# A graph network in five stages on one core: the destination-row gather of the edge filter moved into the second convolution, and a shorter key chain

## The chip, the cores and the metric

The kernel runs on one core of one Trainium2 chip. The metric is the device time of one execution in microseconds, from the first to the last instruction of the core, with what little lies around it. Five engines work on their own instruction streams and meet only at semaphores: PE (TensorE), DVE (VectorE), ACT (ScalarE), POOL (GpSimd) and SP (SyncE). SP issues plain DMAs, POOL issues the indirect ones (gathers and scatters by an index column).

## The reference

100,000 nodes with 128 features, 50,000 edges sorted by destination. Four layers in turn, each with a layer norm and relu ahead and a residual behind it. What matters here is the second convolution of the first layer and the edge filter of the second:

```python
h = jnp.maximum(_layernorm(x, axis=-1), 0.0)
x = x + _L0_gnn_ref(h, ...)          # two mean-aggregating convolutions; gathers x[src], sums by dst
h = jnp.maximum(_layernorm(x, axis=-1), 0.0)
x = x + _L1_gnn_ref(h, edge_attr_20, src, dst, edge_weight, ...)
h = jnp.maximum(_layernorm(x, axis=-1), 0.0)
x = x + _L2_gnn_ref(h, edge_index, edge_weight, ...)
h = jnp.maximum(_layernorm(x, axis=-1), 0.0)
x = x + _L3_gnn_ref(edge_index, h)

def _L1_gnn_ref(x, f_ij, idx_i, idx_j, rcut_ij, ...):
    h = x @ W_in2f.T + b_in2f
    Wij = shifted_softplus(f_ij @ W_f1.T + b_f1)
    Wij = (Wij @ W_f2.T + b_f2) * rcut_ij[:, None]
    x_ij = h[idx_j] * Wij                                      # idx_j = dst: sorted
    agg = jax.ops.segment_sum(x_ij, idx_i, num_segments=n_atoms)   # idx_i = src: in no order
    ...
```

## The kernel before

The program is a chain of passes, each closed by a barrier of all engines and a clearing of its semaphores. In order: constants, plan, first_pass (first convolution), second_pass (second convolution), filter_edges, filter_nodes, linear_pass, last_pass. A plan made on the chip decides between a sorted path and a general one; the passes of the general path (`edge_pass` and `node_pass`, four between second_pass and filter_edges and four at the end) are skipped here, but each still costs its barriers. `@k.only(...)` marks what is skipped.

second_pass works in 196 steps (STEPS) of four tiles of 128 nodes and two blocks of 128 edges. Every engine runs the same numbered rounds, and each stage of a step has a lag: the stage of step i runs in round i + lag. POOL gathers two blocks of source rows per round (L1539, `stage`, eight steps deep, free again when PE has transposed them), SP loads the nodes' rows and the residual and stores the result (`move_rows`, L1227, 256 KB each), PE transposes, multiplies and sums through a one-hot matrix that DVE writes (`write_select`, L1245, "select"), DVE adds the bias to the residual (L1555) and adds that to PE's sum (L1562), which gives `y`. With A = 7 and L = 4, the sum of tile i runs in PE's round i + 11, `y` in DVE's round i + 12, its store in SP's round i + 13.

filter_edges works in 196 pairs of blocks (256 edges). Per pair POOL gathers two blocks of destination rows (L606, `rows`, lag 0) and, 11 rounds later, scatters two blocks of sums with add (L614) into `sums`. A scatter must not be in flight beside the next pair's, since both may add to one row: before each pair's scatter POOL waits until the pair before it has landed (`s_add`). DVE makes row statistics (L633 to L640), the hidden layers, the messages, and for each pair the keys: `same` compares source indices (L671), `dup` finds rows with an equal key earlier in the pair (L675), and the chain L679 to L682 sends duplicates to spare rows; L685 writes the scatter's indices `sidx`, after a wait for the scatter four pairs back. POOL's code is unrolled; the others loop.

## Time and profile before

| | us |
|---|---|
| median of 3 runs | 4840.45 (4839.67 to 4844.76) |
| the profiled execution | 4842.99, its span 4841.2 |
| mean granted TensorE clock | 0.887 |
| busy: PE / DVE / POOL / ACT | 4195.8 / 3929.2 / 3232.8 / 3067.3 |
| second_pass, first gather to last `y` | 897.0 to 1661.3 |
| filter_edges, first gather to last scatter's issue | 1678.5 to 2980.5 |
| indirect DMAs on POOL: L614 / L606 / L1539 | 633.2 / 398.8 / 435.8 busy |

How to read it: the time is the sum of passes that don't overlap, so each pass has a bound of its own and the shares of the whole span say little. A row of the timeline gives start, duration, engine, line, operation, and in brackets how long the engine had been idle before it and what ended that ("issue": nothing that the profile shows). POOL's DMA_INDIRECT is the time in which POOL writes an indirect DMA's descriptors, not the transfer. Starts are us from the span's start.

### The profile page before, as it was taken

The numbers are of one execution on the slowest core, as the hardware profiler recorded it, in microseconds if no ns is written. First come the engines' busy times: TensorE is split into PE (matmuls) and PEld (weight loads), VectorE is DVE, ScalarE is ACT, GpSimd is POOL, SyncE is SP. The second block draws the span as 40 slices with busy tenths as digits, with TensorE's granted clock in tenths as the row PEclk, the third lists the DMA queues.
The fourth block names the chain that finished last, engine by engine and source line by source line (L and its number), as shares of the span: only waits on it lengthen the run. The fifth ranks groups of instructions, "written<-read, shape, count | busy, mean of one in ns | idle before, by whom it ended". The sixth has DMA issues, their size and how long they took to land. (4 is left out here: it accounts for less than half of the span.)

```text
span 4841.2 us, 125232 instructions
## 1 busy us (share of the span) xinstructions
PE 4195.8 (87%) x28688; PEld 3616.5 (75%) x28689; DVE 3929.2 (81%) x13164; ACT 3067.3 (63%) x8460; POOL 3232.8 (67%) x3407
## 2 busy tenths in 40 slices
PE   1899999899999777777777775999969999969998
PEld 1899999799999755666656663666658888858886
DVE  4899999466666588888888884999969999958887
ACT  0899999444444355555555553999955555558886
POOL 1777776466666278888888884444478888657774
PEclk7899999899999877666677666999979999989999
DMA  1677777688888544444444444999958888879997
GB/s 57 196 245 245 245 245 240 172 246 242 243 243 243 151 66 65 64 64 63 65 65 64 64 65 85 299 299 299 298 123 197 196 196 196 191 178 250 249 249 192
DMA packets 1472493, 865.87 MB, mean 179 GB/s; under 512 B 136140, under 2 KB 1415919, under 8 KB 1472343
## 3 DMA queue, kind: packets, MB, share of 16 engines
q1 hardware_dynamic: 1353175, 707.52, 52.9%
q0 software_dynamic: 119168, 156.70, 19.2%
q8 instruction: 52, 0.85, 0.1%
q14 instruction: 98, 0.80, 0.1%
HBM read 525.25 MB, written 338.63 MB: 178 GB/s over the span
## 5 line engine op out<-in xcount | busy, mean ns | idle before, releaser
L1245 DVE TENSOR_TENSOR select<-lane,place 128x1024 f32<-128x1024 f32 x784 | 955.1, 1219 | 22.6 <-PEq L118 14.8
L614 POOL DMA_INDIRECT sums<-summed,sidx x392 | 633.2, 1615 | 147.9 <-issue 117.0
L1539 POOL DMA_INDIRECT stage<-table,src_col x392 | 435.8, 1112 | 300.5 <-PE ps_a L1609 198.7
L1318 POOL DMA_INDIRECT stage<-x,src_col x392 | 445.2, 1136 | 278.0 <-issue 140.3
L1693 POOL DMA_INDIRECT stage<-table,src_col x392 | 496.0, 1265 | 100.6 <-issue 82.6
L606 POOL DMA_INDIRECT rows<-table,dst_col x392 | 398.8, 1017 | 200.8 <-issue 115.8
L729 ACT ACTIVATE h<-rows,shift,rstd 128x128 f32<-128x128 f32 x392 | 171.8, 485 | 548.4 <-DVE shift L646 548.4
L1901 POOL DMA_INDIRECT stage<-table,src_col x392 | 406.6, 1037 | 130.8 <-issue 129.0
L1477 PE MATMUL ps_c<-ring,select 128*128 x3136 | 479.1, 275 | 0.0
L1631 PE MATMUL ps_c<-ring,select 128*128 x3136 | 478.2, 275 | 0.0
L1854 PEld LDWEIGHTS ps_c<-ring,select 128*128 128x128 f32 x3136 | 382.0, 192 | 95.2 <-issue 95.2
L1965 PEld LDWEIGHTS ps_c<-ring,select 128*128 128x128 f32 x3136 | 382.3, 192 | 94.3 <-issue 94.3
L894 POOL TENSOR_TENSOR x<-x,bias 128x512 f32<-128x512 f32 x196 | 257.4, 1313 | 290.2 <-POOLq L58 290.2
L774 PE MATMUL ps_a<-ident,h 128*128 128x128 f32 x392 | 148.3, 387 | 323.9 <-ACT h L729 322.8
L1477 PEld LDWEIGHTS ps_c<-ring,select 128*128 128x128 f32 x3136 | 414.1, 192 | 0.0
L1631 PEld LDWEIGHTS ps_c<-ring,select 128*128 128x128 f32 x3136 | 413.2, 192 | 0.0
L1587 ACT ACTIVATE ring<-ps_sum,share_col 128x128 f32 (+1 forms) x392 | 122.9, 364 | 413.3 <-PE ps_sum L1617 413.3
L1854 PE MATMUL ps_c<-ring,select 128*128 x3136 | 382.9, 275 | 0.4 <-DVE select L1245 0.4
L1965 PE MATMUL ps_c<-ring,select 128*128 x3136 | 383.0, 275 | 0.0
L1562 DVE TENSOR_TENSOR y<-ps_c,res 128x512 f32<-128x512 f32 x196 | 135.6, 692 | 285.5 <-PE ps_c L1631 285.5
L803 PE MATMUL ps_sum<-msg,same 128*128 128x132 f32 x1568 | 349.3, 396 | 17.4 <-DVE msg L694 16.7
L803 PEld LDWEIGHTS ps_sum<-msg,same 128*128 128x128 f32 x1568 | 325.4, 302 | 33.7 <-DVE msg L694 18.1
(237 smaller groups left out, 11990.1 us busy)
## 6 DMA issues: line engine op xcount, KB each, us to landing
table<-y SPq DMA_DIRECT2D x390, 264.0 KB, 5.3
node_x<-table SPq DMA_DIRECT2D x390, 264.0 KB, 4.0
table<-y SPq DMA_DIRECT2D x390, 256.0 KB, 2.7
sums<-zeros SPq DMA_DIRECT2D x195, 264.0 KB
agg<-sums SPq DMA_DIRECT2D x195, 264.0 KB, 5.2
node_x<-x SPq DMA_DIRECT2D x195, 256.0 KB, 3.0
node_x<-table SPq DMA_DIRECT2D x195, 256.0 KB, 3.5
res<-x SPq DMA_DIRECT2D x195, 256.0 KB, 3.1
```

What stands on the lines that cost most here:

```text
L606: pool.indirect_dma_start(out=rows[:, s, q, :], out_offset=None, in_=table, in_offset=bass.IndirectOffsetOnAxis(ap=k.dst_col[:, i * 2 + q: ...
L614: pool.indirect_dma_start(out=sums, out_offset=bass.IndirectOffsetOnAxis(ap=sidx[:, s, q:q + 1], axis=0), in_=summed[:, s, q, :], in_offse ...
L803: last = t.matmul(k.ps_sum[:, s % 2, q * W:(q + 1) * W], same[:, s % 2, c, q * P:(q + 1) * P], msg[:, s % 2, c, :], start=(c == 0), stop=( ...
L1245: return v.tensor_tensor(select[:, slot, :, :], k.lane[:, :].unsqueeze(1).to_broadcast([P, T * B, P]), k.place[:, bass.ds(i * T * B, T * B ...
L1318: pool.indirect_dma_start(out=stage[:, s, q, :], out_offset=None, in_=table, in_offset=bass.IndirectOffsetOnAxis(ap=k.src_col[:, e * B + q ...
L1477: last = t.matmul(where[:, j, :], select[:, s % 4, j * B + q, :], ring[:, bass.ds(places[j * B + q], D)], start=False, stop=(q == B - 1))
L1539: pool.indirect_dma_start(out=stage[:, s, q, :], out_offset=None, in_=table, in_offset=bass.IndirectOffsetOnAxis(ap=k.src_col[:, e * B + q ...
L1631: last = t.matmul(where[:, j, :], select[:, s % 4, j * B + q, :], ring[:, bass.ds(places[j * B + q], D)], start=False, stop=(q == B - 1))
L1693: pool.indirect_dma_start(out=stage[:, s, q, :], out_offset=None, in_=table, in_offset=bass.IndirectOffsetOnAxis(ap=k.src_col[:, e * B + q ...
L1854: last = t.matmul(where[:, j, :], select[:, s % 4, j * B + q, :], ring[:, bass.ds(places[j * B + q], D)], start=False, stop=(q == B - 1 an ...
L1901: pool.indirect_dma_start(out=stage[:, s, q, :], out_offset=None, in_=table, in_offset=bass.IndirectOffsetOnAxis(ap=k.src_col[:, e * B + q ...
L1965: last = t.matmul(where[:, j, :], select[:, s % 4, j * B + q, :], ring[:, bass.ds(places[j * B + q], D)], start=False, stop=(q == B - 1 an ...
```

## The change

filter_edges no longer gathers the first block of each pair itself. A new DRAM table `early` (196 x 128 rows of 128 floats) holds these rows in order of use. second_pass fills it: POOL gathers, in round e + 22 (AFTER), the rows of block 2e from the part of its own output that has landed (`gather_early`), and SP copies them to `early` in round e + 23 (`keep_early`). So that POOL may read these rows, SP counts landed stores in `land` (lag 15), and POOL waits for step e + 7's count. In the filter, SP loads a block of `early` two rounds ahead, and POOL gathers only the second block, also two rounds ahead. For the general path there is a new pass, `early_pass`, skipped here. On DVE the keys' chain is a precomputed `aside` = spare - key, one min-and-multiply, and one add that writes `sidx` (three instructions fewer), the two `dup` reductions no longer wait for each other, and L633 is gone.

```diff
-def filter_edges(k, a, name, table, sums):
+def filter_edges(k, a, name, table, early, sums):
...
     dup, tgt, spares = (sb(x, [P, 2]) for x in ("dup", "tgt", "spares"))
-    junk, idle = sb("junk", [P, PAIR]), sb("idle", [P, 2])
+    junk, aside, idle = sb("junk", [P, 2, PAIR]), sb("aside", [P, BLOCKS]), sb("idle", [P, 2])
     earlier = sb("earlier", [P, 2, PAIR])
...
     s_add = k.lasting_sem(f"{name}_add")
+    s_early = [k.sem(f"{name}_early{s}") for s in range(4)]
     s_krow, s_rbf = [k.sem(f"{name}_krow{s}") for s in range(2)], [k.sem(f"{name}_rbf{s}") for s in range(2)]
...
                     stage(i - n, (s - n) % 4)
-        for i in range(16):
+        for i in range(-4, 16):
             one(i, i % 4)
...
                     sp.dma_start(krow[:, s % 2, :], a["src"][bass.ds(i * PAIR, PAIR)].rearrange("(o n) -> o n", o=1).to_broadcast([P, PAIR])).then_inc(s_krow[s % 2], 16)
-            every_round(sp, ((0, radial), (5, keys)))
...
+            def early_rows(i, s):
+                if known(i, 4):
+                    sp.wait_ge(s_h, i - 3)
+                sp.dma_start(rows[:, s, 0, :], early[bass.ds(i * P, P), :]).then_inc(s_early[s], 16)
+            every_round(sp, ((-2, early_rows), (0, radial), (5, keys)))
...
                     pool.wait_ge(s_h, i - 3)
-                for q in range(2):
-                    pool.indirect_dma_start(out=rows[:, s, q, :], out_offset=None, in_=table,
-                                            in_offset=bass.IndirectOffsetOnAxis(ap=k.dst_col[:, i * 2 + q:i * 2 + q + 1], axis=0)).then_inc(s_got[s], 16)
+                pool.indirect_dma_start(out=rows[:, s, 1, :], out_offset=None, in_=table,
+                                        in_offset=bass.IndirectOffsetOnAxis(ap=k.dst_col[:, i * 2 + 1:i * 2 + 2], axis=0)).then_inc(s_got[s], 16)
...
-            for r in range(pairs + 11):
-                for lag, stage in ((11, scatter), (0, gather)):
+            for r in range(-2, pairs + 11):
+                for lag, stage in ((11, scatter), (-2, gather)):
                     if live(r - lag):
...
             link = Chain(dve, s_chain, 2)
-            klink = Chain(dve, s_link, 8)
+            klink = Chain(dve, s_link, 5)
...
                 link.round(i)
-                dve.wait_ge(s_got[s], uses(i, s, 4, 2))
-                v.tensor_tensor(idle[:, 1:2], k.spare[:, :], k.spare[:, :], ALU.add)
+                dve.wait_ge(s_early[s], uses(i, s, 4, 1))
+                dve.wait_ge(s_got[s], uses(i, s, 4, 1))
                 for q in range(2):
...
                 for q in range(2):
-                    klink(v.tensor_tensor_reduce(out=junk[:, :], in0=same[:, s % 2, q, :], in1=earlier[:, q, :], scale=1.0, scalar=0.0,
-                                                 op0=ALU.mult, op1=ALU.add, accum_out=dup[:, q:q + 1]))
...
-                key = k.add_col[:, bass.ds(i * 2, 2)]
-                klink(v.tensor_scalar(dup[:, :], dup[:, :], 1.0, None, ALU.min))
-                klink(v.tensor_tensor(tgt[:, :], spares[:, :], key, ALU.subtract))
-                klink(v.tensor_tensor(tgt[:, :], tgt[:, :], dup[:, :], ALU.mult))
-                klink(v.tensor_tensor(tgt[:, :], tgt[:, :], key, ALU.add))
+                    v.tensor_tensor_reduce(out=junk[:, q, :], in0=same[:, s % 2, q, :], in1=earlier[:, q, :], scale=1.0, scalar=0.0,
+                                           op0=ALU.mult, op1=ALU.add, accum_out=dup[:, q:q + 1]).then_inc(s_link, 1)
+                klink.k += 2
+                dve.wait_ge(s_link, klink.base + klink.k)
...
+                klink(v.scalar_tensor_tensor(tgt[:, :], dup[:, :], 1.0, aside[:, bass.ds(i * 2, 2)], ALU.min, ALU.mult))
                 if known(i, 4):
                     dve.wait_ge(s_add, 32 * (i - 3))
-                v.tensor_copy(sidx[:, s, :], tgt[:, :]).then_inc(s_keys, 1)
+                v.tensor_tensor(sidx[:, s, :], tgt[:, :], k.add_col[:, bass.ds(i * 2, 2)], ALU.add).then_inc(s_keys, 1)
                 klink.end()
...
             dve.wait_ge(s_filled, 2)
+            for q in range(2):
+                v.tensor_scalar(aside[:, q::2], k.add_col[:, q:BLOCKS:2], -1.0, spares[:, q:q + 1], ALU.mult, ALU.add).then_inc(s_filled, 1)
+            dve.wait_ge(s_filled, 4)
...
-def second_pass(k, a, name, table, out):
+def gather_early(pool, ahead, table, rows, e, s, s_ahead, s_kept):
...
+    if e >= 8:
+        pool.wait_ge(s_kept[s], 16 * (e // 8))
+    pool.indirect_dma_start(out=ahead[:, s, :], out_offset=None, in_=table,
+                            in_offset=bass.IndirectOffsetOnAxis(ap=rows, axis=0)).then_inc(s_ahead[s], 16)
...
+def keep_early(sp, early, ahead, e, s, s_ahead, s_kept):
...
+    sp.wait_ge(s_ahead[s], uses(e, s, 8, 1))
+    sp.dma_start(early[bass.ds(e * P, P), :], ahead[:, s, :]).then_inc(s_kept[s], 16)
...
+def early_pass(k, name, table, early):
...
+    ahead, rounds = k.own("ahead", [P, 8, D]), Rounds(0)
+    s_ahead, s_kept = [k.lasting_sem(f"{name}_ahead{s}") for s in range(8)], [k.sem(f"{name}_kept{s}") for s in range(8)]
...
+    with k.nc.Block() as block:
+        @block.gpsimd
+        @k.only("general")
+        def _(pool):
+            rounds.run_straight(((0, lambda e, s: gather_early(pool, ahead, table, k.dst_col[:, e * B:e * B + 1], e, s, s_ahead, s_kept), STEPS),))
...
+        @block.sync
+        @k.only("general")
+        def _(sp):
+            rounds.run(sp, ((0, lambda e, s: keep_early(sp, early, ahead, e, s, s_ahead, s_kept), STEPS),))
+            for e in range(STEPS - 8, STEPS):
+                sp.wait_ge(s_kept[e % 8], uses(e, e % 8, 8, 1))
...
+def second_pass(k, a, name, table, out, early):
...
     A, L = 7, 4
-    rounds = Rounds(A + L + 2)
+    rounds, AFTER = Rounds(A + L + 2), LEAD + A + L + 5
+    longer = Rounds(AFTER + 1)
     TURNS = STEPS + A
+    assert LEAD >= WINDOW // B
     residual, bias = a["x"], k.B["L0_1"]
     stage, x, res, y = sb("stage", [P, 8, B, D]), sb("node_x", [P, 8, T, D]), sb("res", [P, 8, T, D]), sb("y", [P, 4, T, D])
+    ahead = sb("ahead", [P, 8, D])
     plain_t, h_t = sb("plain_t", [P, 2, B, D]), sb("h_t", [P, 4, T, D])
...
     s_got = [k.lasting_sem(f"{name}_got{s}") for s in range(8)]
+    s_ahead, s_kept = [k.lasting_sem(f"{name}_ahead{s}") for s in range(8)], [k.sem(f"{name}_kept{s}") for s in range(8)]
+    s_landed = k.sem(f"{name}_landed")
     s_x, s_res, s_stored = ([k.sem(f"{name}_{n}{s}") for s in range(c)] for n, c in (("x", 8), ("res", 8), ("stored", 4)))
...
-            rounds.run(sp, ((NODE - 2, load, STEPS), (NODE + L + 2, store, STEPS), (NODE, load_residual, STEPS)))
-            for i in range(STEPS - 4, STEPS):
-                sp.wait_ge(s_stored[i % 4], uses_last(i, i % 4, 4))
+            def land(i, s):
+                sp.wait_ge(s_stored[s % 4], uses_last(i, s % 4, 4))
+                sp.nop().then_inc(s_landed, 1)
...
+            def keep(e, s):
+                keep_early(sp, early, ahead, e, s, s_ahead, s_kept)
...
+            longer.run(sp, ((NODE - 2, load, STEPS), (NODE + L + 2, store, STEPS), (NODE, load_residual, STEPS),
+                            (NODE + L + 4, land, STEPS), (AFTER + 1, keep, STEPS)))
+            for e in range(STEPS - 8, STEPS):
+                sp.wait_ge(s_kept[e % 8], uses(e, e % 8, 8, 1))
...
                                             in_offset=bass.IndirectOffsetOnAxis(ap=k.src_col[:, e * B + q:e * B + q + 1], axis=0)).then_inc(s_got[s], 16)
-            rounds.run_straight(((0, gather, STEPS),))
...
+            def early_rows(e, s):
+                pool.wait_ge(s_landed, min(e + LEAD + 1, STEPS))
+                landed = out[0:min((e + LEAD + 1) * T * P, N), :]
+                gather_early(pool, ahead, landed, k.dst_col[:, e * B:e * B + 1], e, s, s_ahead, s_kept)
...
+            longer.run_straight(((0, gather, STEPS), (AFTER, early_rows, STEPS)))
...
         sums = [nc.dram_tensor(f"sums{n}", [N + SPARES, W], FP32, kind="Internal").ap() for n in range(5)]
+        early = nc.dram_tensor("early", [STEPS * P, D], FP32, kind="Internal").ap()
         k.ps_a, k.ps_b, k.ps_c = (k.ps(f"ps_{c}", [P, 8, P]) for c in "abc")
...
         with k.one_pass():
-            second_pass(k, a, "t1", tables[0], tables[1])
+            second_pass(k, a, "t1", tables[0], tables[1], early)
         with k.one_pass():
...
         with k.one_pass():
-            filter_edges(k, a, "e2", tables[1], sums[2])
+            early_pass(k, "q2", tables[1], early)
...
+        with k.one_pass():
+            filter_edges(k, a, "e2", tables[1], early, sums[2])
         with k.one_pass():
```

## Rows read from the trace of the kernel before

**Rows 1.** Busy by stretch: length; PE, PEld, DVE, ACT, POOL (instructions); PEclk, DMA share, GB/s

```profile
1200.00:1400.00 200.00, 200.00 (x1801) 200.00 (x1800) 127.97 (x160) 82.81 (x212) 120.58 (x106) 1.00 0.85 243
1713.00:2916.00 1203.00, 910.93 (x4105) 733.65 (x4104) 989.58 (x4472) 628.24 (x1864) 976.08 (x740) 0.69 0.44 65
```

**Rows 2.** Timeline of POOL, one pair in the filter's middle

```profile
2201.49 1.63 POOL L614 DMA_INDIRECT sums<-summed,sidx  x1 [0.30 <-issue]
2203.43 1.59 POOL L614 DMA_INDIRECT sums<-summed,sidx  x1 [0.30 <-issue]
2205.32 1.01 POOL L606 DMA_INDIRECT rows<-table,dst_col  x1 [0.30 <-issue]
2206.64 0.98 POOL L606 DMA_INDIRECT rows<-table,dst_col  x1 [0.30 <-issue]
2207.93 1.69 POOL L614 DMA_INDIRECT sums<-summed,sidx  x1 [0.30 <-issue]
```

**Rows 3.** Timeline of POOL, the filter's last pairs, where no gathers are left

```profile
2936.71 1.55 POOL L614 DMA_INDIRECT sums<-summed,sidx  x1 [0.30 <-issue]
2940.87 1.65 POOL L614 DMA_INDIRECT sums<-summed,sidx  x1 [2.61 <-DMA sums<-summed,sidx]
...
2977.05 1.55 POOL L614 DMA_INDIRECT sums<-summed,sidx  x1 [2.48 <-DMA sums<-summed,sidx]
```

**Rows 4.** Timeline of DVE, index writes that waited for a scatter's landing

```profile
2206.87 0.17 DVE L685 CAST sidx<-tgt 128x2 int32<-128x2 f32 x1 [0.27 <-DMA sums<-summed,sidx]
...
2940.21 0.17 DVE L685 CAST sidx<-tgt 128x2 int32<-128x2 f32 x1 [1.66 <-DMA sums<-summed,sidx]
```

**Rows 5.** Timeline of DVE, first filter rounds with keys: the index writes

```profile
1702.99 0.31 DVE L685 CAST sidx<-tgt 128x2 int32<-128x2 f32 x1
...
1735.65 0.17 DVE L685 CAST sidx<-tgt 128x2 int32<-128x2 f32 x1
```

**Rows 6.** Timeline of DVE, ends of one round's key chain, and one L633

```profile
2205.84 0.17 DVE L679 TENSOR_SCALAR dup<-dup 128x2 f32<-128x2 f32 x1
...
2206.44 0.16 DVE L682 TENSOR_TENSOR tgt<-tgt,add_col 128x2 f32<-128x2 f32 x1
...
2210.52 0.16 DVE L633 TENSOR_TENSOR idle<-spare 128x1 f32<-128x1 f32 x1 [1.28 <-DMA rows<-table,dst_col]
```

**Rows 7.** Timeline of DVE and POOL, one round of second_pass

```profile
1301.44 1.22 DVE L1245 TENSOR_TENSOR select<-lane,place 128x1024 f32<-128x1024 f32 x1
...
1302.16 1.30 POOL L1539 DMA_INDIRECT stage<-table,src_col  x1 [1.23 <-PE ps_a L1609]
...
1303.77 0.94 POOL L1539 DMA_INDIRECT stage<-table,src_col  x1 [0.30 <-issue]
```

**Rows 8.** Timeline of last_pass, a gather's issue that began ahead of the select

```profile
4500.67 0.95 POOL L1901 DMA_INDIRECT stage<-table,src_col  x1 [0.30 <-issue]
4500.93 1.22 DVE L1245 TENSOR_TENSOR select<-lane,place 128x1024 f32<-128x1024 f32 x1
```

**Rows 9.** DMA over 3200 to 3400, in filter_nodes

```profile
DMA packets 117856, 59.75 MB, mean 299 GB/s; under 512 B 3569, under 2 KB 117856, under 8 KB 117856
```

**Rows 10.** DMA issues: what, queue, count, KB each, median us from issue to landing

```profile
table<-y SPq DMA_DIRECT2D x390, 256.0 KB, 2.7
...
stage<-table,src_col POOLq DMA_INDIRECT x1176, 4.1
rows<-table,dst_col POOLq DMA_INDIRECT x392, 2.6
```

**Rows 11.** Timeline across two borders: four skipped passes between, and none

```profile
1660.58 0.69 DVE L1562 TENSOR_TENSOR y<-ps_c,res 128x512 f32<-128x512 f32 x1 [1.39 <-PE ps_c L1631]
1677.79 0.91 SPq L587 DMA_DIRECT2D rbf<-edge_attr  x2
...
3531.12 0.69 DVE L928 TENSOR_TENSOR y<-ps_c,x 128x512 f32<-128x512 f32 x1
...
3536.84 2.04 SPq L1227 DMA_DIRECT2D node_x<-table  x4
```

## The prediction

> **What bounds the kernel now.** I read the busy times by stretch first, then POOL's timeline in the filter and at its end, then DVE's waits there, then one round of second_pass. A pair's four indirect DMAs are 740 instructions in 1203 us of the filter, so 185 pairs at 6.50 us each [rows 1]. POOL's timeline shows where they go: two scatters of 1.63 and 1.59, two gathers of 1.01 and 0.98, and an idle 0.30 ahead of each that nothing releases, 6.4 in this pair [rows 2]. POOL waits for nobody there; it issues without a break. DVE is busy 989.58/185 = 5.35 us per pair [rows 1]; in the filter's first rounds with keys, with buffers full, it made six rounds in 32.66 us, 5.44 each [rows 5]. So POOL bounds the filter, DVE follows 1.1 us behind. PE is busy 4.92 us per pair at a granted clock of 0.69 [rows 1] and kept up with those rounds of 5.44.
>
> But a second bound stands close behind POOL: the wait for the previous pair's scatters to land. In the filter's end, where no gathers are left, POOL idles 2.61 and 2.48 us between a pair's second scatter and the next pair's first, ended by the landing; from 2940.87 to 2977.05 are six pairs, 6.03 us each [rows 3]. In the middle that gap holds two gathers, 2205.02 to 2207.93 = 2.91 us [rows 2]: only 0.3 to 0.4 more than the landing takes. The landing is hidden today by the very gather that goes.
>
> second_pass is bound by PE: busy 200 of 200 us at clock 1.00 [rows 1]. It gathers twice per round, 106 in 200 us, so a round is 3.77 us; of it POOL idles 1.23, released by PE [rows 1, 7].
>
> **The filter's rounds.** One gather goes: 1.01 + 0.30 = 1.31 us of POOL's time per pair. What is late next is the landing. Its time has two bounds. From the end's rows the whole round is 6.03 [rows 3]. From the middle: DVE's index write waits for the same semaphore; it began at 2206.87, which is 1.85 us behind the second scatter's end at 2205.02 [rows 2, 4]; in the end it began at 2940.21, 1.95 behind 2938.26, and POOL started 0.66 later, at 2940.87 [rows 3, 4]. So gap = 1.85 + 0.66 = 2.51 and round = 1.63 + 0.30 + 1.59 + 2.51 = 6.03. Both give 6.03, which I take. For the range: down to 5.90 if the landing is 0.1 quicker with one gather fewer behind it, up to 6.20 if the load of `early` and DVE's work stretch it. The gain is 0.47 us x 185 = 87 us, not 1.31 x 185 = 242.
>
> The remaining gather takes 1.3 us of the 2.5 us gap and costs nothing. Its wait for `h` of the pair four back now falls due one round behind ACT instead of three. DVE's write waits for the landing T; `h` follows T by some 3.4 us by the order of DVE's and ACT's work (messages, soften, hidden, scale, then two activations), while POOL reaches the gather at T + 0.66 + 3.52 + 0.30 = 4.5; behind it a further 0.9 us of gap is free. So 2 us of cover.
>
> A page would make the landing longer: the Trainium skill, "DMA: Bandwidth & Descriptors", § Anatomy of one DMA — SWDGE (gpsimd) path, fits 2.0 us plus bytes over 436e3 per DMA, 2.16 us for these 67.6 KB. It would turn the round into 6.34 and the gain into 30 us. The trace's landing, 1.85 and 1.95 behind the descriptors' end, is shorter.
>
> **DVE's part.** The chain's first to last of four small instructions spans 2205.84 to 2206.60, 0.76 us; one instruction at 0.2 remains, and L633 (0.16) goes [rows 6]. With the two reductions no longer in turn, DVE's round falls from 5.44 to about 4.7. Against 6.03 that is hidden: worth nothing in the steady rounds. It counts only in the fill, in the three rounds with keys ahead of the first scatter (2 us), where also the first pairs wait for one gather instead of two (about 3 us): 5 us, 0 to 8. The two instructions that fill `aside` cost under 1 us once.
>
> **SP and DMA in the filter.** SP loads 64 KB of `early` where POOL gathered 64 KB: the same bytes, at a DMA share of 0.44 [rows 1]. The load is two rounds ahead, 12 us, against 2.6 us for a gather's landing [rows 10]. Nothing.
>
> **second_pass, the steady rounds.** POOL gets a third issue. Issues cost 0.94 alone. But one that begins while DVE's select runs does not go on until the select ends: at 1302.16 it began inside the select of 1301.44 to 1302.66, took 1.30, and ended 0.80 behind it [rows 7]; one that began 0.26 us ahead of a select took 0.95, unhindered, though the select ran over most of it [rows 8]. So only the start is caught. Three issues are 3 x (0.94 + 0.30) = 3.72 us, and of a round of 3.77 us the select takes 1.22: with free starts 1.24 apart one of the three is nearly always caught. That need not cost a full 0.36, because the pattern locks: an issue caught by the select ends 0.80 behind it, the next begin at 1.10 and 2.34 behind the select's end, the following select begins at 3.77 - 1.22 = 2.55, and the third next, at 3.58, is caught again. A whole turn is 3.77, PE's own round; the margin is 0.2 us at the start that must come ahead of the select. Above that the bytes per round grow from 896 to 1024 KB, 243 GB/s to about 278; filter_nodes moves 299 [rows 1, 9]. I take 0.03 us per round for missed locks and the fuller DMAs, 5 us over 175 rounds; bounds 0 and 0.11 (20 us).
>
> The Trainium skill speaks otherwise of the lock: "SBUF — State Buffer", § Who interferes with whom, says that a `tensor_tensor` with both inputs in SBUF disturbs only GpSimd's reads, and infers that descriptor writing is free of it. The select is such an instruction and the 1.30 us issue contradicts that. By the page the third issue would cost nothing at all here.
>
> **The new waits in second_pass.** POOL waits for the count of landed stores; behind it in POOL's stream stand the next steps' source gathers, and PE waits for those. The count for round r comes in SP's round r - 1, behind the store of tile r - 14, whose `y` is made in DVE's round r - 2, right behind PE's sums of round r - 3. The next gather, of step r + 1, follows within 3 us and lands 4.1 us later [rows 10], in PE's round r - 1; PE wants it in round r + 2. Two rounds, 7.5 us, are left, so the waits are covered. SP's `keep` waits for a gather issued two rounds, 7.5 us, after the count it answers, against about 5.5 us; should it be late, it would hold up SP's next loads, which are four rounds early.
>
> **The tail of second_pass.** The last seven early gathers wait for the last store. It lands 2.7 us behind its issue, at about 1664 [rows 10, 11]. Then seven issues at 1.25 us = 8.8, 2.6 for the last landing (its issue is within it, so 1.25 comes off), 0.5 for SP's issue and 2.7 for its landing: 13 us (10 to 16) with nothing beside it, since every other engine stands at the barrier.
>
> **The passes' borders.** From the last `y` to the next pass's first load are 17.21 us with four skipped passes between, and 5.72 with none [rows 11]: 2.9 us for each skipped pass. `early_pass` adds one: 3 us. The border of 5.72 also clears filter_nodes' 26 semaphores, so one costs 0.2 at most; thirteen more, 0 to 2.6: I take 1 us.
>
> **Sum.** -87 - 5 + 5 + 13 + 3 + 1 = -70 us, against the profiled execution's 4842.99: 4773. The median of the runs is 2.5 lower, so I predict 4770.5.
>
> **Rivals.**
> (A) The forecast: the landing takes the gather's place. 0.69.
> (B) POOL becomes second_pass's bound, because the caught start is not absorbed: 1.30 + 0.30 + 0.94 + 0.30 + 0.94 + 0.30 = 4.08 us instead of 3.77, 54 us over 175 rounds in place of my 5. Time 4770.5 + 49 = 4820. For it: three issues and one catch are more than a round. Against: the locked turn above. 0.12.
> (C) The gather comes off in full, because the landing is quicker in the steady state than at the end; the round falls to 6.50 - 1.31 = 5.19, and the time to 4770.5 - 155 = 4615. The rows of the wait speak against it. 0.03.
> (D) The other side: second_pass loses the lock in every round, that is, the start that should come ahead of the select falls just inside it, and each turn pays a whole select, 3.77 + 1.22 = 4.99 us, 214 us. Time 4770.5 + 209 = 4980. Place: POOL's third issue, seen as PE waiting for `stage` at L1604. It makes the kernel slower from 0.43 us per round on (75/175), a round of 4.20. Against it: a longer round gives more margin, 0.2 us already. Chance 0.05 with milder forms.
> (E) The landing lengthens once it stands alone, to a round of 6.35: gain 28 us, and with the costs of 22 and the fill's 5 the time is 4829.5. This is also the result by the page's fit. 0.11.
>
> **Range and chances.** A's bounds: 5.90 us a round, 8 in the fill, cheap second_pass give 4735; 6.20 and 20 us in second_pass give 4817. The range 4740 to 4820 holds most of A and half of B. About 0.2% (10 us) is what a measurement can tell from none. Faster by more: A, B, C and half of E, 0.89; within: 0.05, from E; slower: D and the worst of E, 0.06.
>
> **What would show it.** In the filter: L614's idle of about 2.5 us ended by its own DMA at each pair, 6.03 us per pair, L685 waiting about 1.2 us every round, L606 never waited for. In second_pass: POOL without the 1.23 us idle, three issues per round, one of them near 1.6 us long, PE still at 200 of 200. Between: L606's first issue some 17 us behind where second_pass's `y` ended before. Wrong it would be if the pair went below 5.9 or above 6.2, or if PE began to wait for `stage`.

## The result and the profile after

| us | before | after |
|---|---|---|
| median of the runs | 4840.1 (4839.67 to 4844.76) | 4807.02 (4802.77 to 4813.57) |
| the profiled execution, its span | 4842.99, 4841.2 | 4802.77, 4801.0 |
| second_pass, last `y` | 1660.6 | 1700.5 |
| filter_edges, first to last scatter | 1713.8 to 2978.9 | 1770.6 to 2948.7 |
| last scatter to the end | 1862.3 | 1852.3 |

The ratio is 0.9932, 95% interval 0.9916 to 0.9948: a gain of 33 us where 70 were forecast. The same kernel once more, at another time (below), took 4784.91, ratio 0.9893 (0.9878 to 0.9908): 54 us. The direction held and 4807 lies within the range; the size did not hold.

The stretches of [rows 1] in the profile of after (length; PE, PEld, DVE, ACT, POOL; PEclk, DMA share, GB/s):

```profile
1200.00:1400.00 200.00, 194.72 (x1701) 189.75 (x1699) 121.42 (x151) 78.68 (x200) 154.59 (x150) 1.00 0.91 262
1000.00:1600.00 600.00, 582.73 (x5102) 569.39 (x5101) 364.88 (x450) 236.48 (x600) 463.74 (x447) 1.00 0.90 261
1771.00:2948.00 1177.00, 889.20 (x4192) 718.27 (x4190) 901.26 (x3804) 633.18 (x1887) 835.70 (x574) 0.72 0.45 67
```

second_pass now makes 447 issues, 149 rounds, in 600 us: 4.03 us a round instead of 3.77. PE is no longer busy throughout, and among its waits is the one that the forecast named as a sign of being wrong, PE's wait for `stage` (us in all from 1000 to 1600, times, longest):

```profile
PE ps_b L1665 <- DMA stage<-table,src_col: 7.1, 7, 1.5
```

The filter's share fell as meant. POOL and DVE in the filter's middle, against [rows 2, 4]:

```profile
2205.77 1.70 POOL L619 DMA_INDIRECT sums<-summed,sidx  x1 [0.99 <-DMA sums<-summed,sidx]
2207.77 1.55 POOL L619 DMA_INDIRECT sums<-summed,sidx  x1 [0.30 <-issue]
2209.63 1.01 POOL L611 DMA_INDIRECT rows<-table,dst_col  x1 [0.30 <-issue]
2211.90 1.70 POOL L619 DMA_INDIRECT sums<-summed,sidx  x1 [1.25 <-DMA sums<-summed,sidx]
...
2211.16 0.16 DVE L688 TENSOR_TENSOR sidx<-tgt,add_col 128x2 int32<-128x2 f32 x1 [1.14 <-DMA sums<-summed,sidx]
```

The second scatter's issue ends at 2209.32; DVE's index write starts 1.84 behind, POOL's next scatter 2.58 behind. In [rows 3] the same gap, with no gather in it, was 2.61 and 2.48. The gather sits inside it and costs nothing; the landing sets the pair.

A round and a half of second_pass on POOL and DVE, against [rows 7]:

```profile
1302.13 0.94 POOL L1494 DMA_INDIRECT ahead<-table,dst_col  x1 [0.30 <-issue]
1303.38 1.57 POOL L1594 DMA_INDIRECT stage<-table,src_col  x1 [0.30 <-PE ps_a L1670]
1305.26 0.94 POOL L1594 DMA_INDIRECT stage<-table,src_col  x1 [0.30 <-issue]
1306.51 0.94 POOL L1494 DMA_INDIRECT ahead<-table,dst_col  x1 [0.30 <-issue]
1307.76 0.98 POOL L1594 DMA_INDIRECT stage<-table,src_col  x1 [0.30 <-issue]
...
1302.92 1.22 DVE L1251 TENSOR_TENSOR select<-lane,place 128x1024 f32<-128x1024 f32 x1
...
1306.70 1.22 DVE L1251 TENSOR_TENSOR select<-lane,place 128x1024 f32<-128x1024 f32 x1
```

POOL idles only its 0.30 between issues. The issue of 1303.38 began 0.46 into the select and ended 0.81 behind it: 0.63 us lost. The one of 1307.76 began 1.06 in, also ended 0.82 behind it, and lost 0.04: this is the locked turn of the forecast. Both kinds occur. Of 473 issues from 960 to 1600, 131 began during the select and ended 0.80 to 0.85 behind it (mean 1.24 us). 29 more began in `res<-res,bias`, which starts 0.08 ahead of the select's end; 13 of them ended 0.82 behind it (1.26 to 1.48 us) and 16, all within its first 0.03 us, were not held. 120 began in `y<-ps_c,res`, which reads PSUM, and 193 with none of the three running, and these took 0.93 to 0.96.

### The profile page after: what moved, and what is told of

Same layout as the page of the kernel before. It is cut to its first block and busy times, and to the rows that moved or that the text cites. A ratio compares the mean times of both kernels' runs of the same rounds, so it can differ in the third digit from the quotient of the medians.

```text
span 4801.0 us, 125663 instructions
## 1 busy us (share of the span) xinstructions
PE 4167.0 (87%) x28688; PEld 3586.0 (75%) x28689; DVE 3813.0 (79%) x12382; ACT 3061.4 (64%) x8460; POOL 3213.8 (67%) x3407
## 5 line engine op out<-in xcount | busy, mean ns | idle before, releaser
L619 POOL DMA_INDIRECT sums<-summed,sidx x392 | 617.1, 1574 | 285.6 <-DMA sums<-summed,sidx 223.0
L1754 POOL DMA_INDIRECT stage<-table,src_col x392 | 496.1, 1266 | 100.3 <-issue 75.5
L1594 POOL DMA_INDIRECT stage<-table,src_col x392 | 397.3, 1013 | 152.8 <-issue 145.8
L1962 POOL DMA_INDIRECT stage<-table,src_col x392 | 399.8, 1020 | 130.8 <-issue 126.2
L809 PE MATMUL ps_sum<-msg,same 128*128 128x132 f32 x1568 | 336.5, 385 | 16.3 <-DVE msg L697 15.1
L809 PEld LDWEIGHTS ps_sum<-msg,same 128*128 128x128 f32 x1568 | 311.0, 290 | 33.1 <-DVE msg L697 16.4
L780 PEld LDWEIGHTS ps_a<-ident,h 128*128 128x128 f32 x392 | 69.1, 176 | 340.0 <-issue 206.0
```

The lines of the kernel that those rows point to most:

```text
L619: pool.indirect_dma_start(out=sums, out_offset=bass.IndirectOffsetOnAxis(ap=sidx[:, s, q:q + 1], axis=0), in_=summed[:, s, q, :], in_offse ...
L809: last = t.matmul(k.ps_sum[:, s % 2, q * W:(q + 1) * W], same[:, s % 2, c, q * P:(q + 1) * P], msg[:, s % 2, c, :], start=(c == 0), stop=( ...
L1594: pool.indirect_dma_start(out=stage[:, s, q, :], out_offset=None, in_=table, in_offset=bass.IndirectOffsetOnAxis(ap=k.src_col[:, e * B + q ...
L1754: pool.indirect_dma_start(out=stage[:, s, q, :], out_offset=None, in_=table, in_offset=bass.IndirectOffsetOnAxis(ap=k.src_col[:, e * B + q ...
L1962: pool.indirect_dma_start(out=stage[:, s, q, :], out_offset=None, in_=table, in_offset=bass.IndirectOffsetOnAxis(ap=k.src_col[:, e * B + q ...
```

## The experiments

Three readings of second_pass's lost time stood against each other. Theory 1: issues of POOL caught by DVE's select. Theory 2: SP held by the new wait in `keep`, since in after's 600 us SP waits there and no longer for `y`:

```profile
SPq L1501 <- DMA ahead<-table,dst_col: 189.6, 106, 4.6
SPq L1233 <- DVE y L1623: 19.2, 24, 1.7
```

That is 190 us of waiting in 600. Theory 3: the bytes, 14% more a round.

**The filter's part alone.**

```diff
-                sp.dma_start(rows[:, s, 0, :], early[bass.ds(i * P, P), :])...
+                sp.dma_start(rows[:, s, 0, :], table[bass.ds(i * P, P), :])...
-            longer.run_straight(((0, gather, STEPS), (AFTER, early_rows, STEPS)))
+            rounds.run_straight(((0, gather, STEPS),))
```

All else that the change added to second_pass, and `early_pass`, are out as well.

> The filter's part of the change alone: second_pass is that of the kernel before (no third gather, no keep, no land), early_pass is out, and the filter loads 128 consecutive rows of its table where the changed kernel loads `early` (so these rows are not the edges' rows; the output differs by that). All theories share the filter's term: a pair takes 6.03 us instead of 6.50, first to last scatter about 1178 us instead of 1265, and second_pass ends as before, at about 1661. Time 4840 - 87 = 4753, 4745 to 4760. If the filter owed part of its gain or loss to what second_pass does beside it, the time would lie outside.

Measured 4740.26 (ratio 0.9793, 0.9777 to 0.9809), first to last scatter 1170.7, second_pass's last `y` at 1662.9. The filter's gain is real. The changed kernel is 67 us slower (4807 - 4740); between the two profiles, 62 apart, 38 of them are second_pass, 17 its tail and the border, and 7 the filter itself, whose code differs in the source of one load. The time lies 5 us below the range expected, for that shorter filter. (The result is not the reference's: the rows loaded are other ones.)

**Half a select.** It writes four of the eight one-hot matrices, leaves the others out of the sums, and takes 0.64 us.

```diff
-                write_select(v, k, select, i, s % 4).then_inc(s_select, 1)
+                write_half(v, k, select, i, s % 4).then_inc(s_select, 1)
...
+    return v.tensor_tensor(select[:, slot, 0:4, :], k.lane[:, :].unsqueeze(1).to_broadcast([P, 4, P]),
+                           k.place[:, bass.ds(i * T * B, 4)].unsqueeze(2).to_broadcast([P, 4, P]), ALU.is_equal)
```

> The changed kernel, but in second_pass DVE writes only the first four of the eight one-hot matrices of a step (0.64 us instead of 1.22; the rest stay zero, so those sums are left out). Theory 1 (an issue of POOL that begins inside the select waits for its end, and three issues plus these waits are longer than PE's round): the catches get shorter and rarer, the round of second_pass falls from 4.0 us to about 3.8, its last y comes at about 1662 to 1670 instead of 1700, time about 4775. Theory 2 (SP, held by its copy of the early rows until they have landed, brings loads and stores late) and theory 3 (the 128 KB more per round): the round stays at 4.0 us, time about 4807.

Measured 4759.08 (0.9832, 0.9816 to 0.9848). From 1000 to 1600:

```profile
1000.00:1600.00 600.00, 599.93 (x5394) 599.70 (x5393) 301.20 (x477) 249.05 (x635) 454.81 (x475) 1.00 0.98 277
```

PE is the bound again, at 277 GB/s and a DMA share of 0.98, with the third issue and `keep` in place; the last `y` is at 1663.3 and the time 16 us below what theory 1 was expected to give, since the round went all the way back to 3.78. (This profile is of the slowest of its four executions, 4775.76; what it has above the median does not lie in second_pass.) So the bytes were not it (theory 3 falls), and the select was.

**`keep` three rounds later.**

```diff
-    longer = Rounds(AFTER + 1)
+    longer = Rounds(AFTER + 4)
...
-                            (NODE + L + 4, land, STEPS), (AFTER + 1, keep, STEPS)))
+                            (NODE + L + 4, land, STEPS), (AFTER + 4, keep, STEPS)))
```

> The changed kernel with SP's copy to `early` three rounds later (lag 26 instead of 23), so that SP does not have to wait for the early gather's landing. Theory 2 (SP's hold is what PE pays for): SP's 190 us of waiting for `ahead` in 600 us go, the round falls to about 3.8 us, time about 4775. Theory 1: SP's wait goes but the round stays at 4.0 us, since POOL is as busy as before; the tail grows by some us; time 4805 to 4812. Theory 3: as theory 1.

Measured 4794.22 (0.9907, 0.989 to 0.9923), but not through second_pass, whose last `y` stays at 1698.7:

```profile
1000.00:1600.00 600.00, 583.89 (x5113) 570.63 (x5112) 366.02 (x452) 239.62 (x604) 464.07 (x447) 1.00 0.92 263
```

447 issues again, while SP's wait for `ahead` is gone. Theory 2 falls: SP's wait was slack. Of the 11 us between the two profiles 10 lie in the filter, 1168.0 instead of 1178.1, with the same code. The kernels with this filter code took 1167 to 1171 us from first to last scatter in the four profiles taken on one chip at one time (the filter alone, half a select, this one and the next), and 1175 to 1181 in three profiles on two other chips. Whether the chip or the hour makes this was not separated; a difference of 10 us in the filter says nothing of an edit elsewhere.

**The select in eight pieces**, in the whole computation:

```diff
-                write_select(v, k, select, i, s % 4).then_inc(s_select, 1)
+                write_columns(v, k, select, i, s % 4).then_inc(s_select, 1)
...
+    for n in range(T * B):
+        made = v.tensor_scalar(select[:, slot, n, :], k.lane[:, :], k.place[:, bass.ds(i * T * B + n, 1)], None, ALU.is_equal)
```

> The changed kernel, whole, but in second_pass the select is eight tensor_scalar instructions of 128 columns (one per one-hot matrix, its place as a scalar) instead of one tensor_tensor of 1024. Theory 1: no issue can be caught for longer than one such instruction, about 0.15 to 0.2 us, if they catch at all; the round falls to 3.8 us, time about 4775, so it beats both kernels. DVE pays about 0.3 us per round more, which it has. If the eight instructions hold POOL through one after the other, the round stays at 4.0 or more. Theories 2 and 3: 4807.

Measured 4754.31 (0.9826, 0.9809 to 0.9842), better than both kernels and 21 us below the expectation.

```profile
1000.00:1600.00 600.00, 600.00 (x5397) 600.00 (x5396) 459.56 (x1590) 249.23 (x636) 455.16 (x476) 1.00 0.97 277
```

```profile
1299.36 0.94 POOL L1501 DMA_INDIRECT ahead<-table,dst_col  x1 [0.30 <-issue]
1300.61 1.07 POOL L1601 DMA_INDIRECT stage<-table,src_col  x1 [0.30 <-issue]
1301.98 0.94 POOL L1601 DMA_INDIRECT stage<-table,src_col  x1 [0.30 <-issue]
1303.23 0.94 POOL L1501 DMA_INDIRECT ahead<-table,dst_col  x1 [0.30 <-issue]
...
1303.19 1.74 DVE L1258 TENSOR_SCALAR select<-lane,place 128x128 f32<-128x128 f32 x8
```

DVE works longer on the select (1.74 for 1.22 us), and the issue of 1303.23, begun inside it, takes 0.94. second_pass's last `y` is at 1662.7. Two issues of 503 from 960 to 1600 took 1.67, ending 0.82 behind a `res<-res,bias` that began 0.17 after they did; no other took more than 1.08. Theory 1 is shown from two sides: with the whole select the last `y` of the changed kernel came at 1683 to 1701 in four profiles, with half a select or eight pieces at 1662 to 1664 in five. Of the 53 us against the changed kernel, 38 are second_pass and 11 the filter, whose code is the same.

**The same edit on the kernel before.**

```diff
-                write_select(v, k, select, i, s % 4).then_inc(s_select, 1)
+                write_columns(v, k, select, i, s % 4).then_inc(s_select, 1)
```

> The kernel before with only the select of second_pass in eight column instructions. Theory 1: PE bounds second_pass there (200 of 200 us busy), POOL has 1.23 us of idle, so catches cost nothing and the time stays at 4840, within 5. If the column form were faster by itself, the 50 us that the same edit took off the changed kernel would show here too.

Measured 4838.48 (0.9994, 0.9984 to 1.0003). Before, 169 of 343 issues began in the select too, 1.32 us each, one a round. With two issues a round POOL had 1.23 us to spare; with three it has 0.05. The catch is old, only its price is new.

**No gather in the filter at all**, both blocks loaded by SP.

```diff
+                sp.dma_start(rows[:, s, 1, :], table[bass.ds(i * P, P), :]).then_inc(s_early[s], 16)
...
-                for lag, stage in ((11, scatter), (-2, gather)):
+                for lag, stage in ((11, scatter),):
```

> The changed kernel, but POOL gathers nothing in the filter: SP loads both blocks of a pair, the second from consecutive rows of the table (they are not the edges' rows; the output differs by that). If the landing of the scatters bounds the pair, the gather that is left is free and the pair stays at 5.9 to 6.03 us, the time within 15 of 4807. If POOL's own issues bound it, the pair falls by 1.3 to 1.55 us, the time by 250.

Measured 4806.8 (0.9923, 0.9903 to 0.9943), first to last scatter 1193.8:

```profile
2204.46 1.55 POOL L614 DMA_INDIRECT sums<-summed,sidx  x1 [0.30 <-issue]
2208.63 1.55 POOL L614 DMA_INDIRECT sums<-summed,sidx  x1 [2.62 <-DMA sums<-summed,sidx]
```

The gap stays 2.6 with nothing in it, so the remaining gather takes no time from the pair. No version of this pair goes below about 5.95 us on average while the landing is waited for. Without the gather the pair is even a little longer, 6.11 against 6.03 over the whole filter (1193.8 us against 1178.1), above what was expected, and no run says why; the time is that of the changed kernel only because second_pass ended at 1683.5 in this profile and not at 1700.5.

**The key chain alone**, on the kernel before; both block gathers stay in the filter.

```diff
-            klink = Chain(dve, s_link, 8)
+            klink = Chain(dve, s_link, 5)
...
+                klink(v.scalar_tensor_tensor(tgt[:, :], dup[:, :], 1.0, aside[:, bass.ds(i * 2, 2)], ALU.min, ALU.mult))
...
-                v.tensor_tensor(idle[:, 1:2], k.spare[:, :], k.spare[:, :], ALU.add)
```

> The kernel before with only DVE's part of the change: the shorter key chain, the two reductions without a wait between, L633 gone; both gathers stay in the filter. The prediction's step: DVE is hidden behind POOL, so a pair stays at 6.50 us and the time at 4840, within 4. Rival: DVE's 0.7 us per round do count where its index write or its statistics hold up POOL; then 4840 minus something up to 100.

Measured 4897.12 (1.0109, 1.0092 to 1.0126): 55 us slower, a clear miss. Two places hold it. The filter's first to last scatter took 1290.3 instead of 1265.1, and last_pass, whose code nobody touched, 556.7 instead of 524.9. POOL's rows in the filter (1780 to 2940), first of before, then of this kernel; then last_pass in the same order:

```profile
L614 POOL DMA_INDIRECT sums<-summed,sidx x358 | 578.9, 1617 | 115.9 <-issue 108.2 <-DMA sums<-summed,sidx 7.7
L606 POOL DMA_INDIRECT rows<-table,dst_col x350 | 357.8, 1022 | 106.7 <-issue 104.2 <-DMA sums<-summed,sidx 1.8 <-ACT h L729 0.6
...
L1901 POOL DMA_INDIRECT stage<-table,src_col x358 | 371.6, 1038 | 109.2 <-issue 108.6 <-ACT ring L1934 0.6
```

```profile
L614 POOL DMA_INDIRECT sums<-summed,sidx x350 | 580.5, 1659 | 106.7 <-issue 106.7
L606 POOL DMA_INDIRECT rows<-table,dst_col x350 | 366.9, 1048 | 106.6 <-issue 100.8 <-DMA sums<-summed,sidx 5.8
...
L1901 POOL DMA_INDIRECT stage<-table,src_col x365 | 410.7, 1125 | 111.4 <-issue 107.7 <-ACT ring L1934 3.7
```

Each scatter's issue is 0.042 longer and each gather's 0.026: 2 x 0.042 + 2 x 0.026 = 0.136 us a pair, 26 us over 193 pairs. In last_pass each of 392 issues is 0.087 longer, 34 us. In the filter POOL issues nearly without a break in both kernels. In last_pass PE was busy 299.0 of 300 us (4350 to 4650) before and is 284.7 here: here, and not before, POOL's issues hold it up.

**The same, with last_pass's select in eight pieces.**

```diff
 def last_pass(k, a, name, table, out):
...
-                write_select(v, k, select, i, s % 4).then_inc(s_select, 1)
+                write_columns(v, k, select, i, s % 4).then_inc(s_select, 1)
```

> The kernel before with DVE's shorter key chain (4897.12 alone), and now last_pass's select written by eight tensor_scalar of 128 columns instead of one tensor_tensor; the whole computation. last_pass, whose code was the same, took 556.7 us in the chain-alone kernel and 524.9 in the kernel before. Theory 1 (those 32 us are POOL's issues caught inside the select, in an unlucky phase): with no select to be caught in, last_pass falls to 525 or less in the profile, filter_edges stays at about 1290, and the time comes to about 4865 (4855 to 4872). Rival (the 32 us come from something else: where buffers lie, DMA, PE's waits for h): last_pass stays near 557, time 4890 to 4900.

Measured 4852.37 (1.0029, 1.0018 to 1.0041). From first to last gather last_pass falls from 556.7 to 504.4, and the mean issue from 1125 to 986 ns:

```profile
L1908 POOL DMA_INDIRECT stage<-table,src_col x365 | 360.0, 986 | 111.3 <-issue 107.3 <-ACT ring L1941 4.0
```

By its last `y`, which is what the time sees, last_pass falls from 589.4 to 548.5 us, 8 below the 556.8 of the kernel before; PE is busy 300 of 300 us (4350 to 4650). The filter stays at 1288.2; the time is 3 us below the range expected. So last_pass's 32 us were caught issues. That the filter's 25 are the same is argued from its issues' lengths, not tried.

**The whole change, columns in second_pass, and the old long key chain**, from the kernel with `write_columns`:

```diff
-            klink = Chain(dve, s_link, 5)
+            klink = Chain(dve, s_link, 8)
...
-                klink(v.scalar_tensor_tensor(tgt[:, :], dup[:, :], 1.0, aside[:, bass.ds(i * 2, 2)], ALU.min, ALU.mult))
...
+                klink(v.tensor_tensor(tgt[:, :], tgt[:, :], key, ALU.add))
```

> The whole change with the second convolution's select in eight pieces (4754.31), but with the key chain of the kernel before, L633 included: the gather's move without the chain edit. Theory (the landing of the scatters bounds the pair at 5.95 to 6.0 us, DVE's 5.4 is hidden): filter 1167 to 1181 from first to last scatter, time 4750 to 4768. Rival (with one gather gone DVE's chain stands close enough to the pair to matter): pair 6.2 or more, filter 1215 or more, time 4795 or more. The first rounds with keys should be 2 us longer in all, either way.

Measured 4788.04 (0.9894, 0.9878 to 0.9911). The pair is 6.02 us against 5.95 with the short chain (its middle, pairs 10 to 180), first to last scatter 1178.5 against 1167.1, and from the last `y` to the first scatter 2.5 us more, as expected of the first rounds with keys. The rival's 6.2 falls. But the time is 34 us above the short chain's. Between the two profiles, 41 apart, 19 lie in linear_pass, unchanged: 678.4 us from its first to its last gather instead of 659.1. POOL's rows there, short chain and long:

```profile
L1761 POOL DMA_INDIRECT stage<-table,src_col x379 | 481.1, 1269 | 87.8 <-issue 59.3 <-DVE eshift L1821 27.7 <-ACT plain L1866 0.8
L1772 POOL TENSOR_TENSOR inner<-stats 128x6 f32<-128x6 f32 x189 | 39.6, 210 | 3.7
```

```profile
L1761 POOL DMA_INDIRECT stage<-table,src_col x369 | 361.6, 980 | 85.2 <-issue 74.1 <-ACT plain L1866 9.4 <-DVE eshift L1821 1.8
L1772 POOL TENSOR_TENSOR inner<-stats 128x6 f32<-128x6 f32 x184 | 162.0, 880 | 3.2
```

The same instructions run in two locked patterns. In one the select catches a gather's issue (1269 ns mean) and POOL's small `inner` takes 210; in the other it catches `inner` (880; 134 of 140 began in the select and ended within 0.1 us behind it) and the gathers go free, and that one is the slower: DVE, some 498 of 500 us busy in both, makes 170 selects in 640 us instead of 175. Its small `var<-square,inner` takes 211 ns there instead of 161. Why these two patterns differ in length was not taken further.

**Columns in last_pass too**, and before that two halves there, both on the kernel with `write_columns` in second_pass:

```diff
 def last_pass(k, a, name, table, out):
...
-                write_select(v, k, select, i, s % 4).then_inc(s_select, 1)
+                write_two(v, k, select, i, s % 4).then_inc(s_select, 1)
```

where `write_two` is two `tensor_tensor` of four columns, and then `write_columns` in its place.

> The changed kernel with the select of second_pass in eight columns, and in last_pass in two tensor_tensor instructions of 512 columns instead of one of 1024. last_pass is paced by POOL's two gathers, 2.5 us of issues in a round of 2.67. If the catches make up the difference there too, a catch is at most 0.6 us instead of 1.2 and last_pass gets up to 20 us shorter: 4735 to 4750. If the DMA (0.95 busy) or ACT sets the round there, nothing: 4754.

> The whole change with the select as eight tensor_scalar of 128 columns in second_pass (4754.31 that way) and now in last_pass too; the whole computation. last_pass took 517.9 us with the one-piece select in that kernel, and 504.4 with eight pieces in the chain-alone kernel, where it had taken 556.7. Theory 1 (caught issues cost time wherever POOL is close to the bound): last_pass 500 to 507 here, time 4740 (4730 to 4750). Rival (the 52 us gained there were a matter of that kernel's phase; two halves gained nothing in this one): last_pass 515 or more, time 4750 or more.

Two halves: 4769.63 (0.9845, 0.9829 to 0.9862), last_pass 516.9 from first to last gather against 517.9, the mean issue 1.017 us against 1.020: two halves with two SBUF inputs each catch as before. The 15 us above 4754 are the filter, 1181.2 in this profile against 1167.1. Eight pieces: 504.3 from first to last gather, as theory 1 said, but the time is 4763.12 (0.9842, 0.9828 to 0.9855), not 4740. last_pass from 4350 to 4650, one piece, then eight:

```profile
4350.00:4650.00 300.00, 300.00 (x2040) 245.66 (x2039) 256.12 (x570) 268.52 (x680) 230.78 (x228) 1.00 0.99 252
4350.00:4650.00 300.00, 300.00 (x2040) 245.51 (x2040) 299.86 (x1363) 275.94 (x687) 229.30 (x233) 1.00 0.98 253
```

PE is busy throughout in both: it bounds last_pass, not POOL, whose catches are absorbed as they were in second_pass of the kernel before. POOL only finishes its gathers earlier. By its last `y` last_pass takes 548.2 us instead of 551.1, so 3 us were to be had there, not 13; another 10 are the filter, 1177.4 here and 1167.1 there. Between 4754 and 4763 these runs can't choose.

**The changed kernel again**, with no edit.

> The changed kernel itself once more, unaltered, beside the kernel before on another chip or another hour: how much its passes vary from profile to profile. If the unlike times of unchanged passes (filter_nodes 554 to 568, linear_pass 659 to 678, last_pass 517 to 557 between kernels) belong to each kernel's own phases, this one repeats within 3 us per pass: second_pass's last y at 1700.5, filter 1178, linear_pass 659, last_pass 518, time 4803 to 4813. If they are a matter of chance in each execution, one of them is off by 8 us or more.

Measured 4784.91 (4782.65 to 4794.98), 22 us below its first runs, while the kernel before gave 4838.98 beside it. The last `y` comes at 1687.1 instead of 1700.5, the filter takes 1175.2, linear_pass 659.0 and last_pass 517.3, as before. So it is mostly second_pass, 13 of the 20 us between the two profiles; that is the expectation's second case, one pass off by more than 8. Three stretches of this profile:

```profile
1050.00:1150.00 100.00, 100.00 (x898) 99.68 (x897) 64.05 (x80) 41.30 (x105) 76.53 (x78) 1.00 0.95 271
1250.00:1350.00 100.00, 97.94 (x856) 95.23 (x855) 60.79 (x75) 39.26 (x100) 76.82 (x77) 1.00 0.91 263
1450.00:1550.00 100.00, 95.20 (x821) 91.70 (x821) 58.85 (x73) 38.35 (x96) 77.76 (x74) 1.00 0.88 255
```

For 200 us POOL nearly keeps up (26 rounds in 100 us, 3.85 each, PE at 100) and the eight-deep `stage` covers the rest; later it makes 24.7. Within each of the two sets the four executions agree (4803 to 4814; 4783 to 4795), and the sets do not overlap: how often the turn locks differs from one set of runs of a program to another. Whether the chip or the hour makes this was not separated. What breaks it in a given round stays open.

## Why the prediction was off

Accounting from the two profiles, spans 4841.2 and 4801.0, in us:

| step | forecast | measured |
|---|---|---|
| filter, first to last scatter | -87 | -87.1 |
| fill | -5 | +0.3 |
| second_pass, to the last `y` | +5 | +39.9 |
| tail, skipped pass, semaphores | +17 | +16.7 |
| last scatter to the end | 0 | -10 |
| sum | -70 | -40 |

**The failed step is the term "0.03 us per round for missed locks and the fuller DMAs".** The mechanism in the text was right: only the start is caught, the issue ends 0.80 behind the select, and some turns lock with a loss of 0.04. The size was not. In place of 0.03 the runs showed 4.03 - 3.77 = 0.26 us a round, and 3.96 - 3.77 = 0.19 in the repetition. Over 174 rounds the first is 45 us. Of the 39.9 that were measured 2.7 stand already at the pass's first `y`, ahead of any third issue, so the rounds cost 37, and the 7 or so between are the lead in `stage`: for the first forty `y` twenty steps still took 75.6 to 75.8 us, as in the kernel before, and afterwards 78 to 83. The arithmetic stood in the forecast, which had the sign for it too (PE waiting for `stage`): three free issues are 3.72 of a round of 3.77, so all but 0.05 us of what is lost to catches in a turn lengthens it. The catch costs 0 to 1 us by where it falls, and the mean here is 3 x (1.037 - 0.94) = 0.29. I took the one favourable phase as the steady state; with 0.05 us to hold it, it does not hold. The lock of the forecast needs its caught issue to be 0.99 us long (3.58 to 4.57), which doesn't fit its own sign "one of them near 1.6 us long" either. And a longer turn need not restore the lock, as the text under rival D has it: in after the turn also settles at a longer period,

```profile
1503.17 1.16 POOL L1494 DMA_INDIRECT ahead<-table,dst_col  x1 [0.30 <-issue]
1507.13 1.28 POOL L1494 DMA_INDIRECT ahead<-table,dst_col  x1 [0.30 <-issue]
1511.21 1.26 POOL L1494 DMA_INDIRECT ahead<-table,dst_col  x1 [0.30 <-issue]
...
1502.30 1.22 DVE L1251 TENSOR_TENSOR select<-lane,place 128x1024 f32<-128x1024 f32 x1
1506.37 1.22 DVE L1251 TENSOR_TENSOR select<-lane,place 128x1024 f32<-128x1024 f32 x1
1510.44 1.22 DVE L1251 TENSOR_TENSOR select<-lane,place 128x1024 f32<-128x1024 f32 x1
```

selects 4.07 us apart, the third issue caught each time for 0.22 to 0.34. That is rival B's turn of 4.08 us. It is not the mean, which lies between A and B in both profiles (4.03 and 3.96), but it should have had far more than 0.12 of the chance. The upper bound of 0.11 us in A was as unfounded, since B's price stood beside it.

**Filter.** -87 came out to the microsecond, and the mechanism is the one named, but the exactness is luck: the gap is 2.57 instead of 2.51, the scatters' issues 1.59 and 1.56 instead of 1.63 and 1.59, the pair before 6.48 instead of 6.50 and counted 195 times instead of 185, and the same filter code took 1167 to 1181 us among the runs. The gather's idle slot is worth nothing and the landing takes its place. By the fit in the Trainium skill, "DMA: Bandwidth & Descriptors", § Anatomy of one DMA — SWDGE (gpsimd) path, an estimate of the landing is 2.16 us, which would make the pair 6.34. The index write starts 1.84 behind the issue here.

**Fill.** Forecast -5, measured +0.3 (35.3 and 35.6 us from first gather to first scatter). The shorter chain did its 2 us: 33.4 us in the kernel with the chain alone, 4.57 us a round in the first rounds with keys, and 2.5 us less than the long chain in its experiment. What ate it is the gather's new place, two rounds ahead, in front of the first scatter in POOL's stream:

```profile
1769.39 0.94 POOL L611 DMA_INDIRECT rows<-table,dst_col  x1 [3.63 <-ACT h L735]
1770.64 1.64 POOL L619 DMA_INDIRECT sums<-summed,sidx  x1 [0.30 <-issue]
...
1766.14 0.37 ACT L764 ACTIVATE summed<-ps_sum 128x264 f32<-128x264 f32 x1
```

The write of the sums that this scatter sends began 4.5 us earlier. In the kernel before, and in the one without a gather in the filter, the scatter followed 0.65 behind them, first of before:

```profile
1713.11 0.37 ACT L758 ACTIVATE summed<-ps_sum 128x264 f32<-128x264 f32 x1
...
1748.38 0.37 ACT L758 ACTIVATE summed<-ps_sum 128x264 f32<-128x264 f32 x1
1749.03 1.63 POOL L614 DMA_INDIRECT sums<-summed,sidx  x1 [52.79 <-ACT summed L758]
```

and from the filter's first load to its first scatter the one without a gather took 31.6 us against 36.3.

In the steady rounds the 2 us of cover named for this wait held: it does not appear among the waits.

**The new waits in second_pass.** POOL's were covered, as forecast. SP's wait for the early gather, to which the forecast gave no price, did come (106 waits in 600 us, up to 4.6 us each), and cost nothing: with `keep` three rounds later it goes and the rounds stay.

**DVE's chain: "hidden: worth nothing".** For the moved kernel nearly so: 0.06 us a pair, 11 us in the filter, inside the 1167 to 1181 that the same filter code shows among kernels. But as a rule it was wrong. Alone it costs 55 us; in last_pass that is DVE's select under POOL's issues, in the filter this is argued. In the kernel with columns the long chain costs 34; of the 41 between the profiles 19 lie two passes later.

**Tail and borders.** Nine early gathers 1.25 us apart at the end (1702.38 to 1712.35), against seven; last `y` to the filter's first load 33.86 us, against 17.21: +16.65, forecast 17.

```profile
1711.10 0.94 POOL L1494 DMA_INDIRECT ahead<-table,dst_col  x1 [0.30 <-issue]
1712.35 0.94 POOL L1494 DMA_INDIRECT ahead<-table,dst_col  x1 [0.30 <-issue]
```

**Last scatter to the end.** -10, forecast 0: last_pass 7, filter_nodes 3, both unchanged. In last_pass the mean issue fell from 1.037 to 1.020 us, over 392 issues 7 us, which goes with it; why it fell, and filter_nodes' 3, stay open.

## What to carry to other kernels

Before an engine gets a third piece of work in a round that is already full to a few hundredths, price it at the mean of its disturbed duration, not at the phase in which the disturbance happens to vanish. Where GpSimd issues indirect DMAs back to back, look at which VectorE instruction is running when each one starts: here an instruction of 1.22 us with two SBUF inputs made an issue up to 1.04 us longer. Rewriting it as several with one SBUF input and a per-partition scalar took second_pass's last `y` from 1700.5, or 1687.1 in the repetition, to 1662.7, at more VectorE time. It pays only where POOL holds up the pass: in second_pass of the kernel before, and in last_pass, where PE is busy throughout, it gave nothing or 3 us. So judge a pass by its last result, not by its last gather. And a POOL-paced pass is not comparable between kernels to better than its phase: read an unchanged pass too before giving its difference to the edit.

## What the chip showed that was not expected

- The catch goes, but for the two issues of 503 named above, by the moment of the start, and only instructions with both inputs in SBUF were seen to hold an issue to their end: the `tensor_tensor` select and `res<-res,bias` do, `y<-ps_c,res` with one input in PSUM does not (120 issues of at most 0.96 us), and the `tensor_scalar` of 128 columns costs at most 0.14 us. The Trainium skill, "SBUF — State Buffer", § Who interferes with whom, says that an instruction with at most one SBUF input doesn't contend with GpSimd unless it runs in one of VectorE's two-port modes. `y<-ps_c,res` agrees; whether the `tensor_scalar` ran in such a mode no run shows. The same section infers that a `tensor_tensor` leaves descriptor generation alone; the 1.57 us issue above contradicts this for an indirect DMA, whose issue has an index column in SBUF. Whether the column's read or the writing of descriptors is what is held, no run separates.
- The select catches POOL's own small tensor instruction too (`inner`, mean 880 ns where it does and 210 where it doesn't).
- The same instructions can settle in different periodic patterns: linear_pass took 659 or 678 us and last_pass 525 or 557 with the same code behind another filter, and second_pass's rounds 3.96 or 4.03 us in two profiles of one kernel.
